# First layers on operands turned on the host, ternary weights in one term, and a pair's first scores issued among the last products of the pair before

## The chip, the core and the metric

The kernel is one program on one core of a Trainium2 chip. Its metric is the device time of one execution in microseconds (us). Three runs of the kernel before took 1691.94, 1692.86 and 1695.71 us, median 1692.86.

The core's engines run side by side, each working off its own queue in the order in which the program wrote it: TensorE (PE: matrix products, with PEld as its loading of weights), VectorE (DVE), ScalarE (ACT), GpSimd (POOL) and SyncE (SP), which issues most transfers. An engine waits at an instruction until semaphores that others raise have reached a value, and nothing behind that instruction passes it. The program is written engine by engine with explicit semaphores, so one list of steps, read by every engine, fixes every queue.

## What is computed

Batch 4, sequence 512, width 512; the context is 512 rows of width 256. The reference, cut to what matters:

```python
# x: (4, 512, 512), ctx: (4, 512, 256); LN is a layer norm without weights, eps 1e-5
q = ctx @ Wq0.T + bq0;  k = ctx @ Wk0.T + bk0                 # (4, 512, 128)
att = softmax(q @ k.T, axis=-1)                               # (4, 512, 512)
x = x + LN(x) @ att.T                                         # layer 0, attention

scale = mean(abs(w0));  w_t = clip(round(w0 / (scale + 1e-10)), -1, 1)
x = x + LN(x) @ (w_t * scale).T + b0                          # layer 0, ternary weights

n = LN(x)                                                     # layer 1, attention
q = n @ Wq; k = ctx @ Wk; v = ctx @ Wv                        # 16 query heads, 8 key heads, width 128
x = x + concat_h(softmax(mask(q_h @ k_h.T / sqrt(128))) @ v_h) @ Wo

n = LN(x)                                                     # layer 1, MLP of width 2048
h = silu(n @ w_gate) * (n @ w_up)
x = x + keep_2_largest_of_4(h) @ w_down
```

## The kernel before, in words

**Precision.** TensorE multiplies in a reduced format (`F32R`). To keep the accuracy of f32, each operand is kept as two halves: the high half, rounded by ScalarE, and the low half, what is left of the value, taken by VectorE (from PSUM) or GpSimd (from SBUF). One product is then three matmuls of 128x512: high by high, high by low, low by high (`three`, `products`, L562 to L567).

**Pairs and stages.** The batch of 4 is worked off as two pairs; a pair holds its two batches `b` in SBUF. The loop over pairs (`run`, L347) repeats one list of steps: `first_layers_order()` (layer 0 and the start of layer 1), `group_order` for 8 groups of two heads, the last of them by `last_group_order()`, and `mlp_order` for 4 chunks of the hidden width.

**Steps that the change touches.** A step is a tuple such as `("XM", b, i)`; `i` is one of 4 tiles of 128 rows.

- CT: the context, 128 x 512 at a time, turned by four 128x128 transposes on TensorE, then split into halves. XT: the same for a normalized `x`; AT: for the softmax of layer 0; WT: for the ternary weights. Each of these tiles goes through one of two PSUM banks (ring "t"), ScalarE takes the high half (L788), VectorE the low one (L858), and only then is the bank free.
- K0, Q0: projections for the scores of layer 0. E: one tile of scores, 3 matmuls; VectorE adds a mask of zeros and takes the minimum (L959, the scores are negated), ScalarE takes the exponential (L772), VectorE a reciprocal, and GpSimd multiplies by it (RS, L522).
- LN_STATS: mean and variance of a tile; the fourth also aggregates and has GpSimd compute the reciprocal deviation (L503, L505). LN: VectorE writes `xn` from `x` (L911).
- XM: 12 matmuls, LN(x) by the turned softmax; VectorE adds the result to `x` (L975). FC: 12 matmuls with the two halves of the ternary weights.
- W0_SUM, TERNARY: ScalarE sums |w0| (L791), a matmul with ones (L618) spreads the sum over the partitions, VectorE and GpSimd form the ternary weights times their scale.
- In the last group: Y, the output projection, 6 matmuls a tile through the one bank 7; LN and XT for the MLP; WP, the splits of MLP weights (ScalarE L824, GpSimd L527).
- In the MLP: GU, 24 matmuls; CMP and KEEP, the choice of 2 of 4 on VectorE; HALVES, the split of `h` (ScalarE L839, GpSimd L532); DN, 12 matmuls a tile, added to `x` by VectorE and then stored by SP.

At the end of a pair the list runs KEEP, HALVES(1), DN(0, 0..3), DN(1, 0..3); the next pair begins with its loads of context and `x`, after the stores.

## Time and profile before

| | |
|---|---|
| runs, median (lowest to highest) | 1692.86 us (1691.94 to 1695.71) |
| the profiled execution, its time | 1694.44 us |
| its span in the profile | 1692.7 us |
| mean granted TensorE clock | 0.989 of full |
| TensorE busy | 1630.7 us, 96% of the span, 7784 matmuls and transposes |
| PEld, VectorE, ScalarE, GpSimd busy | 79%, 60%, 43%, 35% |
| DMA | 59.43 MB, mean 35 GB/s |

Busy shares are means over the span. In 40 slices of 42 us, TensorE shows 9 tenths or more in most; the first slice shows 5, and one at the end of the first pair 7. A matmul overlaps the next, so its length in the profile (mean 390 to 409 ns for 128x512) isn't the time it takes of the engine: that is read from the distance between starts. Where a row is a run of instructions (`x24`), its start is that of the first. A bracket at a row's end is the time the engine sat idle before it and what ended that.

### The profile page before, as it was taken

What the parts mean: (1) busy time and instruction counts of PE and PEld (TensorE: products, weight loads), DVE (VectorE), ACT (ScalarE), POOL (GpSimd) and SP (SyncE); (2) the same over time, 40 slices, a digit from 0 to 9 for tenths busy, and PEclk for the clock granted to TensorE, in tenths of its full rate; (3) what the DMA queues carried; (4) which work ended last, traced back from release to release, by engine and by line L of the source; (5) the groups of instructions that cost most, each with busy time, mean ns of one, the idle gap of its engine ahead of it and who ended that gap; (6) DMA issues with size and microseconds to landing.
All of it is one profiled execution on the core that took longest, in us unless ns stands there. A gap on an engine that the chain in (4) does not pass through costs nothing.

```text
span 1692.7 us, 25591 instructions
## 1 busy us (share of the span) xinstructions
PE 1630.7 (96%) x7784; PEld 1334.9 (79%) x7784; DVE 1020.5 (60%) x2174; ACT 734.9 (43%) x1443; POOL 593.9 (35%) x546
## 2 busy tenths in 40 slices
PE   5999999999999899999979999999999998999998
PEld 4777888888888778888757788888888886788886
DVE  6876666666666655436378766666666666644543
ACT  4335555555555342332242455555555553323321
POOL 1434323332332353543314233233323332544532
PEclk9999999999999999999989999999999999999999
DMA  4001001100000210210130001010100011202201
GB/s 146 1 20 32 29 4 31 31 13 19 31 12 1 88 52 24 74 59 4 57 104 1 19 32 32 0 31 31 31 0 31 12 38 51 75 2 73 62 1 50
DMA packets 35151, 59.43 MB, mean 35 GB/s; under 512 B 2432, under 2 KB 19584, under 8 KB 35072
## 3 DMA queue, kind: packets, MB, share of 16 engines
q1 hardware_dynamic: 34000, 55.32, 10.2%
q0 software_dynamic: 544, 2.10, 0.4%
q10 hardware_dynamic: 528, 1.05, 0.2%
q8 instruction: 38, 0.62, 0.1%
q14 instruction: 41, 0.34, 0.1%
HBM read 54.26 MB, written 4.19 MB: 35 GB/s over the span
## 4 chain that ended last, share of the span: by engine, by line
PE 58%; issue 23%; POOL 11%; DVE 5%; ACT 2%; DMA 0%; POOLq 0%; DVEq 0%; ACTq 0%
PE bank L566 39%; PE bank L694 10%; PE bank L584 8%; POOL area L527 5%; POOL area L532 5%; PE bank L731 1%; DVE area L858 1%; ACT area L788 1%; DVE xn L911 1%; DVE prob L959 1%; POOL x L516 1%; ACT area L824 1%; POOL rstd L505 0%; DMA prob<-in_ctx 0%; DVE bn L898 0%
## 5 line engine op out<-in xcount | busy, mean ns | idle before, releaser
L566 PE MATMUL bank<-area 128*128 128x512 f32 x1968 | 539.3, 409 | 6.5 <-DVE area L942 2.4
L566 PE MATMUL bank<-xt,area 128*128 128x512 f32 x2304 | 537.5, 390 | 5.2 <-DVE xt L858 5.2
L566 PEld LDWEIGHTS bank<-xt,area 128*128 128x128 f32 x2304 | 431.7, 188 | 95.9 <-issue 6.4
L566 PEld LDWEIGHTS bank<-area 128*128 128x128 f32 x1968 | 350.4, 191 | 69.7 <-issue 7.3
L858 DVE TENSOR_TENSOR area<-bank,area 128x512 fp32r<-128x512 f32 x416 | 282.5, 688 | 182.9 <-ACT area L788 177.7
L522 POOL TENSOR_SCALAR prob<-prob,srec,any_valid 128x512 f32<-128x512 f32 x272 | 208.5, 772 | 516.0 <-DVE srec L965 514.7
L772 ACT ACTIVATE prob<-prob,smin 128x512 f32<-128x512 f32 x272 | 196.6, 723 | 211.9 <-DVE smin L959 211.9
L527 POOL TENSOR_TENSOR area<-raw,area 128x512 fp32r<-128x512 f32 (+2 forms) x144 | 221.0, 1551 | 165.7 <-ACT area L824 165.4
L788 ACT ACTIVATE area<-bank 128x512 fp32r<-128x512 f32 x320 | 186.7, 588 | 116.0 <-PE bank L584 115.9
L694 PE MATMUL bank<-area 128*128 128x512 f32 x768 | 219.3, 395 | 3.2 <-DVE area L858 3.2
L983 DVE TENSOR_TENSOR prob<-bank,xn 128x512 f32<-128x512 f32 x64 | 44.3, 692 | 259.8 <-ACT xn L828 257.3
L532 POOL TENSOR_TENSOR area<-prob,area 128x512 fp32r<-128x512 f32 x64 | 110.8, 1763 | 226.5 <-ACT area L839 226.5
L584 PE MATMUL bank<-ident,prob 128*128 128x128 f32 x1152 | 175.0, 276 | 15.7 <-DVE area L858 6.1
L959 DVE CUSTOM_DVE_ANT_0 prob<-bank,mask_add 128x512 f32<-128x512 f32 x272 | 183.8, 678 | 6.8 <-PE bank L566 6.4
L584 PEld LDWEIGHTS bank<-ident,prob 128*128 128x128 f32 x1152 | 143.2, 142 | 56.1 <-DVE area L858 10.2
L731 PE MATMUL bank<-area 128*128 128x512 f32 x768 | 178.6, 390 | 1.5 <-POOL area L532 1.5
L694 PEld LDWEIGHTS bank<-area 128*128 128x128 f32 x768 | 142.1, 188 | 39.8 <-DVE area L858 10.5
L731 PEld LDWEIGHTS bank<-area 128*128 128x128 f32 x768 | 143.5, 188 | 34.3 <-POOL area L532 4.2
L975 DVE TENSOR_TENSOR x<-bank,x 128x512 f32<-128x512 f32 x224 | 149.5, 685 | 30.2 <-PE bank L731 19.3
L828 ACT ACTIVATE xn<-bank 128x512 f32<-128x512 f32 x64 | 38.2, 596 | 238.4 <-PE bank L566 238.4
L949 DVE SCALAR_TENSOR_TENSOR area<-bank,area 128x512 fp32r<-128x512 f32 x64 | 44.3, 691 | 139.1 <-ACT area L801 139.1
L801 ACT ACTIVATE area<-bank 128x512 fp32r<-128x512 f32 x96 | 57.1, 594 | 137.0 <-PE bank L566 136.9
(73 smaller groups left out, 1100.7 us busy)
## 6 DMA issues: line engine op xcount, KB each, us to landing
raw<-in_L_ffn_w_gate_up SPq DMA_DIRECT2D x32, 512.0 KB, 3.4
raw<-in_L_xattn_Wq SPq DMA_DIRECT2D x16, 512.0 KB, 3.9
raw<-in_L_xattn_Wo SPq DMA_DIRECT2D x16, 512.0 KB, 3.6
raw<-in_L_ffn_w_down SPq DMA_DIRECT2D x16, 512.0 KB, 3.8
x<-in_x SPq DMA_DIRECT2D x4, 1024.0 KB, 9.0
out<-x SPq DMA_DIRECT2D x8, 512.0 KB, 3.0
prob<-in_ctx POOLq DMA_DIRECT2D x2, 1024.0 KB, 7.0
raw<-in_L_xattn_Wk SPq DMA_DIRECT2D x16, 128.0 KB, 2.2
```

The lines of the kernel that those rows point to most:

```text
L522: pool.tensor_scalar(prob[:, u, i, :], prob[:, u, i, :], srec[:, u, i:i + 1], any_valid[:, b:b + 1], ALU.mult, ALU.mult).then_inc(norm_don ...
L527: pool.tensor_tensor(dst[1], src, dst[0].bitcast(F32), ALU.subtract)\
L532: pool.tensor_tensor(h_t[1][:, e[1], r], h_f[:, r, :], h_t[0][:, e[1], r].bitcast(F32), ALU.subtract).then_inc(h_split, 1)
L566: last = nc.tensor.matmul(dst, w, m, start=i == 0, stop=i == len(ops) - 1)
L584: last = nc.tensor.transpose(tr_ps[n % 2][:, i * P:(i + 1) * P], src(i), ident[:, :])
L694: last = nc.tensor.matmul(o_ps[:, :], w, m, start=(j, k) == (0, 0), stop=(j, k) == (NT - 1, 2))
L731: last = nc.tensor.matmul(bank[RINGS["yf"][at["yf"] % 4]][:, :], w, v, start=(k, m) == (0, 0), stop=(k, m) == (NR - 1, 2))
L772: nc.scalar.activation(prob[:, u, i, :], prob[:, u, i, :], ACT.Exp, bias=smin[:, u, i:i + 1], scale=-1.0, accum_out=ssum[:, u, i:i + 1]).t ...
L788: nc.scalar.activation(dst[0], src, ACT.Copy).then_inc(hi_done, 1)
L858: V.tensor_tensor(dst[1], src, dst[0].bitcast(F32), ALU.subtract).then_inc(bump, amount)
L959: V.tensor_tensor_reduce(out=prob[:, u, i, :], in0=score_ps[at["s"] % 2][:, :], in1=mask_add[:, b, :], scale=1.0, scalar=MIN_START, op0=AL ...
L975: V.tensor_tensor(x[:, b, i, :], bank[RINGS[ring][n % SLOTS[ring]]][:, :], x[:, b, i, :], ALU.add)\
```

## The change

What it does, part by part:

1. **Operands turned on the host.** `x`, the context, Wq0, Wk0 and w0 come a second time or only in the layout that TensorE needs (columns on the partitions). The transposes CT, the first XT, WT and those of the setup go. In their place stand CTS (a batch's context, 128x1024, split by ScalarE and, in pair 0, VectorE; in pair 1, GpSimd) and XS (half of a batch's `x`, 128x1024, split by ScalarE and GpSimd): 2 and 4 a pair. They pass through the three slots of `raw`.
2. **Layer 0's norm taken out of the product.** Since a row of the softmax sums to one, LN(x) @ att.T is rstd * (x @ att.T) - mean * rstd. XM multiplies raw `x`; VectorE adds rstd times the result to `x`; the step XP (ScalarE) has added `nmr`, which is -mean * rstd, to `x` before. GpSimd computes `nmr` with two more small instructions a batch and norm.
3. **Scores of layer 0** (E) get a ring "e" of 4 banks, a minimum by VectorE straight from PSUM, and an exponential by ScalarE from PSUM; RE is their scaling on GpSimd. No mask of zeros is written.
4. **Ternary weights as one term.** w0 holds -1, 0 or 1, exact in one half, for both pairs (computed once, in pair 0), and `scale` is applied by VectorE after the product. FC is 8 matmuls instead of 12.
5. **LN on ScalarE** everywhere, not on VectorE.
6. **The pairs cross.** The loop over pairs is written out twice. `crossing_order()` puts K0, Q0 and E of pair 1 among DN(1, ..) of pair 0, with CTS and XS at their side. SP stores and loads `x` batch by batch in between.
7. **Last group:** the last four Y of batch 1 (YL) use banks 7 and 6 in turn; the list is in another order.
8. Waits of the first product of a step are taken term by term; the weights of a group come in one transfer, not three.

The order below is that of the built programs, engine by engine: line, operation, result and operands, shape, count; names are those of the program (`wqk` the weights of K0 and Q0, `w` the ternary weights, `bank` PSUM).

TensorE, from the last chunk of pair 0 to its end, before (the loop over pairs branches back after it; L731 is DN):

```order
L566 MATMUL bank<-xt,area 128x512 x96
L724 REGISTER_ALU
L731 MATMUL bank<-area 128x512 x51
L728 REGISTER_ALU
L731 MATMUL bank<-area 128x512 x3
L728 REGISTER_ALU
L731 MATMUL bank<-area 128x512 x3
L728 REGISTER_ALU
L731 MATMUL bank<-area 128x512 x39
```

The same place after, L797 is DN, `wqk` K0 and Q0, the groups of 6 are two tiles of E, and the last row is AT(0):

```order
L797 MATMUL bank<-area 128x512 x48
L635 MATMUL bank<-area,wqk 128x512 x24
L797 MATMUL bank<-area 128x512 x12
L635 MATMUL bank<-area 128x512 x6
L797 MATMUL bank<-area 128x512 x12
L635 MATMUL bank<-area 128x512 x6
L797 MATMUL bank<-area 128x512 x12
L635 MATMUL bank<-area 128x512 x6
L797 MATMUL bank<-area 128x512 x12
L635 MATMUL bank<-area 128x512 x6
L654 MATMUL bank<-ident,prob 128x128 x16
```

The eight tiles of DN stood in one piece with three waits inside the first; now four of them stand between K0, Q0 and E of the next pair.

ScalarE in the first layers, before, around the sum over |w0| (L791), with L772 the exponentials and L788 AT and XT:

```order
L772 ACTIVATE prob,ssum<-prob,smin 128x512
L787 REGISTER_ALU
L788 ACTIVATE area<-bank 128x512
L787 REGISTER_ALU
L788 ACTIVATE area<-bank 128x512
L791 ACTIVATE prob,small<-w_raw 128x2048
L771 REGISTER_ALU
L772 ACTIVATE prob,ssum<-prob,smin 128x512
```

After, pair 0, where L858 is AT(1), L878 LN(0), L870 XP(1), L861 the sum, and the last rows WK, WV and XT(0):

```order
L858 ACTIVATE area<-bank 128x512 x4
L878 ACTIVATE xn<-x,nmr,rstd 128x512 x4
L870 ACTIVATE x<-x,nmr 128x512 x4
L861 ACTIVATE prob,small<-xn 128x2048
L908 ACTIVATE area<-raw 128x256 x2
L858 ACTIVATE xt<-bank 128x512 x4
```

TensorE after, at the same place (L692 is the matmul that waits for the sum, the row ahead of it XM(0, 3) and XM(1, 0), L654 AT and XT):

```order
L635 MATMUL bank<-area,xt 128x512 x24
L654 MATMUL bank<-ident,prob 128x128 x8
L635 MATMUL bank<-area,xt 128x512 x12
L654 MATMUL bank<-ident,prob 128x128 x8
L635 MATMUL bank<-area,xt 128x512 x24
L692 MATMUL bank<-small,ones 128x1
L635 MATMUL bank<-area,xt 128x512 x24
L654 MATMUL bank<-ident,xn 128x128 x8
```

The sum stood behind exponentials and one transpose tile; it now stands behind two sets of four tiles on ScalarE, and on TensorE behind the first XM of batch 1.

TensorE, last group into the MLP, before (L694 attention by values, `xn` XT, L566 `area` Y, `xt` GU):

```order
L694 MATMUL bank<-area 128x512 x3
L632 REGISTER_ALU
L584 MATMUL bank<-ident,xn 128x128 x8
L560 REGISTER_ALU
L556 REGISTER_ALU
L566 MATMUL bank<-area 128x512 x6
L556 REGISTER_ALU
L584 MATMUL bank<-ident,xn 128x128 x4
L556 REGISTER_ALU
L584 MATMUL bank<-ident,xn 128x128 x4
L556 REGISTER_ALU
L566 MATMUL bank<-area 128x512 x6
```

After (L760 attention by values, L635 `area` YL):

```order
L654 MATMUL bank<-ident,prob 128x128 x4
L760 MATMUL bank<-area 128x512 x6
L635 MATMUL bank<-area 128x512 x18
L654 MATMUL bank<-ident,xn 128x128 x8
L635 MATMUL bank<-area 128x512 x6
L654 MATMUL bank<-ident,xn 128x128 x8
L635 MATMUL bank<-xt,area 128x512 x48
L654 MATMUL bank<-ident,xn 128x128 x8
```

Three tiles of YL now stand ahead of XT(0), none before.

The diff, cut to its core:

```diff
+def scores_order(b):
+
+    return [("K0", b), ("Q0", b)], tiles("E", b), tiles("RE", b)
...
+def opening_order():
...
+        ("CTS", 0), ("CTS", 1), *k0, *k1, e0[0], e0[1], e0[2], r0[0], e0[3], r0[1], ("XS", 0, 0, 2), e1[0], r0[2],
...
+def crossing_order():
...
+        ("CTS", 0), ("CTS", 1), ("HALVES", 1), *dn[0], ("XS", 0, 0, 2), ("XS", 0, 1, 0), *k0, *k1,
+        dn[1][0], e0[0], e0[1], dn[1][1], r0[0], e0[2], r0[1], e0[3], ("XS", 1, 0, 1), dn[1][2], r0[2], e1[0], r0[3], e1[1],
...
-        ct[0][0], ct[0][1], ct[1][0], ("NO_MASK",), ("K0", 0), ("Q0", 0), ct[1][1], e[0][0], st[0][0], e[0][1],
...
+        ("MASK",), xm[0][3], st[0][3], *st[1], ("LN", 0), ("XP", 1), xm[1][0], *ternary[0:1], ("BIAS", 0), st[1][0],
+        xm[1][1], *ternary[1:], st[1][1], xm[1][2], ("WK",), ("WV",), st[1][2], xt[0][0], xt[0][1], xm[1][3], st[1][3],
...
-            with eng.Fori(0, PAIRS) as pair:
-                outer = cnt.loop(pair, PER_PAIR)
-                steps(first_layers_order() + group_order(True), pair)
+            for pair in range(PAIRS):
+                steps(opening_order() if pair == 0 else crossing_order(), pair)
+                steps(first_layers_order(pair == 0) + group_order(True), pair)
...
-                steps(mlp_order(False, True), pair)
...
+                steps(mlp_order(False, True, pair < PAIRS - 1), pair)
...
+                    sp.wait_ge(ctx_split, 2 * pair + 1)
+                    load_xt(pair, 0, 1, 0)
+                    for half in range(2):
+                        store_x(pair - 1, 0, half)
+                    sp.wait_ge(stored[0], 32 * pair)
+                    load_x(pair, 0)
...
+                        pool.tensor_scalar(nmr[:, b], mv[:, b, :, 0], -1.0, None, ALU.mult).then_inc(rstd_done, 1)
...
+                        pool.tensor_tensor(nmr[:, b], nmr[:, b], rstd[:, b], ALU.mult).then_inc(rstd_done, 1)
...
+                        pool.tensor_scalar(w0_flag[:, i, :], w0_raw[:, i, :], ncut, None, ALU.is_lt).then_inc(flagged, 1)
...
+                        if op == "RE":
+                            pool.tensor_scalar(prob[:, u, i, :], prob[:, u, i, :], srec[:, u, i:i + 1], None, ALU.mult)\
+                                .then_inc(norm_done, 1)
...
+            def terms_ready(b, j):
+                ready("t", made["at", b, j])
+                pe.wait_ge(piece_split, cnt.value("fw", made["xs", b, j // 2]))
...
-                            ready("t", made["w0"])
...
+                        for j in range(KD):
+                            if i == 0:
+                                ready("t", made["xt", b, j])
+                            for k in range(2):
+                                last = nc.tensor.matmul(bank[RINGS["z"][at["z"] % 4]][:, :],
+                                                        xt_b[b][k][:, j, i * P:(i + 1) * P], w0[:, j, :],
...
+                        ring = "y" if op == "Y" else "yl"
...
+                    if op == "E":
+                        act.wait_ge(min_done, cnt.value("min", k + 1))
+                        act.wait_ge(h_split, cnt.value("hs", cnt.n.get("hs", 0) + NR))
+                        nc.scalar.activation(prob[:, u, i, :], bank[RINGS["e"][n % 4]][:, :], ACT.Exp,
+                                             bias=smin[:, u, i:i + 1], scale=-1.0, accum_out=ssum[:, u, i:i + 1])\
+                            .then_inc(taken["e"], 1)
...
+                    elif op == "XP":
+                        b = e[1]
+                        act.wait_ge(rstd_done, cnt.value("rstd", made["rstd", b]))
+                        for i in range(NT):
+                            nc.scalar.activation(x[:, b, i, :], x[:, b, i, :], ACT.Identity, bias=nmr[:, b, i:i + 1])\
+                                .then_inc(shifted, 1)
+                    elif op == "LN":
+                        b = e[1]
+                        act.wait_ge(rstd_done, cnt.value("rstd", made["rstd", b]))
+                        if b == 1 and "tern" in made:
+                            act.wait_ge(ternary_done, cnt.value("tern", made.pop("tern")))
+                        for i in range(NT):
+                            nc.scalar.activation(xn[:, b, i, :], x[:, b, i, :], ACT.Identity, bias=nmr[:, b, i:i + 1],
+                                                 scale=rstd[:, b, i:i + 1]).then_inc(xn_done, 1)
                     elif op in ("K0", "Q0"):
...
-                    elif op == "LN":
-                        b = e[1]
-                        dve.wait_ge(rstd_done, cnt.value("rstd", made["rstd", b]))
-                        for i in range(NT):
-                            V.tensor_scalar(xn[:, b, i, :], x[:, b, i, :], mv[:, b, i, 0:1], rstd[:, b, i:i + 1],
...
+                        V.scalar_tensor_tensor(w0[:, i, :], w0_raw[:, i, :], cut, w0_flag[:, i, :], ALU.is_gt,
+                                               ALU.subtract).then_inc(ternary_done, 1)
...
+                        V.tensor_reduce(smin[:, b, i:i + 1], bank[RINGS["e"][at["e"] % 4]][:, :], AX_X, ALU.min)\
+                            .then_inc(min_done, 1)
...
+                            scale = rstd[:, b, i:i + 1] if op == "XM" else scale0
+                            V.scalar_tensor_tensor(x[:, b, i, :], src, scale, x[:, b, i, :], ALU.mult, ALU.add)\
+                                .then_inc(taken[ring], 1)
...
+        "x_cols": cols(np.asarray(inputs["x"]).swapaxes(1, 2), KD),
+        "ctx_cols": cols(np.asarray(inputs["ctx_1024"]).swapaxes(1, 2), KC),
...
+        "L0_ffn_weight_cols": cols(np.asarray(inputs["L0_ffn_weight"]).T, KD),
```

## Rows read from the trace of the kernel before

**Rows 1.** Windows: stretch, length, PE, PEld, DVE, ACT, POOL busy, PEclk, DMA share, GB/s.
```profile
0.00:120.40 120.40, 99.20 (x471) 78.90 (x472) 91.18 (x209) 43.88 (x83) 38.48 (x49) 0.96 0.18 59
660.00:680.00 20.00, 20.00 (x90) 16.57 (x89) 11.85 (x20) 5.95 (x10) 6.98 (x5) 1.00 0.00 1
560.00:580.00 20.00, 14.48 (x63) 11.14 (x62) 15.48 (x23) 8.11 (x12) 7.82 (x5) 0.83 0.34 105
```

**Rows 2.** Timeline of TensorE, first layers of pair 0: start, length, what, idle before.
```profile
66.19 5.70 PE L566 MATMUL bank<-area,xt 128*128 128x512 f32 x24
71.85 1.25 PE L584 MATMUL bank<-ident,xn 128*128 128x128 f32 x8
75.71 1.03 PE L584 MATMUL bank<-ident,xn 128*128 128x128 f32 x8
...
105.85 2.88 PE L566 MATMUL bank<-xt,area 128*128 128x512 f32 x12
108.57 1.52 PE L566 MATMUL bank<-area 128*128 128x512 f32 x6
...
120.39 0.60 PE L584 MATMUL bank<-ident,prob 128*128 128x128 f32 x4
```

**Rows 3.** Timeline of TensorE: pair 0's last products, and pair 1's first attention transpose.
```profile
824.99 11.97 PE L731 MATMUL bank<-area 128*128 128x512 f32 x51
...
839.65 9.14 PE L731 MATMUL bank<-area 128*128 128x512 f32 x39 [0.27 <-POOL area L532]
...
960.11 0.60 PE L584 MATMUL bank<-ident,prob 128*128 128x128 f32 x4
```

**Rows 4.** Timeline of TensorE, pair 0, last group into MLP.
```profile
565.24 0.96 PE L694 MATMUL bank<-area 128*128 128x512 f32 x3 [0.16 <-DVE area L858]
570.91 1.97 PE L584 MATMUL bank<-ident,xn 128*128 128x128 f32 x8 [4.71 <-DVE xn L911]
...
575.24 1.38 PE L584 MATMUL bank<-ident,xn 128*128 128x128 f32 x8
...
578.38 5.71 PE L566 MATMUL bank<-xt,area 128*128 128x512 f32 x24 [0.37 <-DVE xt L858]
...
607.24 17.98 PE L566 MATMUL bank<-xt,area 128*128 128x512 f32 x78 [2.22 <-DVE xt L858]
```

**Rows 5.** Timeline of VectorE: aggregation and normalization at 38, normalization at 565.
```profile
38.02 0.37 DVE L904 BATCH_NORM_AGGREGATE mv<-bn 128x2 f32<-128x6 f32 x4
...
40.12 1.91 DVE L911 TENSOR_SCALAR xn<-x,mv,rstd 128x512 f32<-128x512 f32 x4
...
565.10 5.75 DVE L911 TENSOR_SCALAR xn<-x,mv,rstd 128x512 f32<-128x512 f32 x4
```

**Rows 6.** Timeline of GpSimd beside the latter: two splits of weights.
```profile
564.80 4.85 POOL L527 TENSOR_TENSOR area<-raw,area 128x1024 fp32r<-128x1024 f32 x2
```

**Rows 7.** Groups of ScalarE by form: what, count | busy, mean ns | idle before.
```profile
L772 ACT ACTIVATE prob<-prob,smin 128x512 f32<-128x512 f32 x272 | 196.6, 723 | 211.9 <-DVE smin L959 211.9
...
L824 ACT ACTIVATE area<-raw 128x1024 fp32r<-128x1024 f32 x48 | 49.9, 1053 | 13.5 <-DMA raw<-in_L_ffn_w_gate_up 13.4
...
L791 ACT ACTIVATE prob<-w_raw 128x2048 f32<-128x2048 f32 x2 | 3.8, 1904 | 0.0
```

**Rows 8.** The same of GpSimd.
```profile
L522 POOL TENSOR_SCALAR prob<-prob,srec,any_valid 128x512 f32<-128x512 f32 x272 | 208.5, 772 | 516.0 <-DVE srec L965 514.7
L527 POOL TENSOR_TENSOR area<-raw,area 128x1024 fp32r<-128x1024 f32 x48 | 116.8, 2445 | 55.5 <-ACT area L824 55.2
```

**Rows 9.** The same of VectorE: the low half of a transposed tile.
```profile
L858 DVE TENSOR_TENSOR area<-bank,area 128x512 fp32r<-128x512 f32 x416 | 282.5, 688 | 182.9 <-ACT area L788 177.7 <-ACT area L809 3.6 <-ACT area L801 1.5
```

**Rows 10.** Timeline of GpSimd at pair 0's end: low halves of h.
```profile
832.71 6.89 POOL L532 TENSOR_TENSOR area<-prob,area 128x512 fp32r<-128x512 f32 x4 [13.87 <-ACT area L839]
```

**Rows 11.** The page's DMA issues: what, size, median us from issue to landing.
```profile
raw<-in_L_ffn_w_gate_up SPq DMA_DIRECT2D x32, 512.0 KB, 3.4
...
prob<-in_ctx POOLq DMA_DIRECT2D x2, 1024.0 KB, 7.0
```

594 lines of the change are left out of this document (313 added, 281 removed), and 9 rows, old and new, of the table MOVES.

## The prediction

> **What bounds the kernel now.** I read the windows first. In the MLP TensorE is the bound with nothing to spare: 90 matmuls in 20 us, 222 ns each, clock 1.00, while VectorE is busy for 11.85 us [rows 1]. The layers 0 are another matter: 0 to 120.4 us holds 99.20 us of PE, at a mean clock of 0.96, beside 91.18 us of VectorE, and 560 to 580 only 14.48 us at 0.83 [rows 1]. So two things can save time: work taken off TensorE where it is full, and waits of TensorE where it is not. The timeline of TensorE then gives a price for each kind of work and the landmarks. 24 matmuls of XM go from 66.19 to 71.85, 236 ns each; 12 of a projection from 105.85 to 108.57, 227 ns; 8 transposes and 12 matmuls from 71.85 to 75.71, of which 2.83 are the matmuls, so 129 ns a transpose [rows 2]. The first group's first transpose stands at 120.39 in pair 0 and at 960.11 in pair 1 [rows 2, 3]; pair 0's last product ends at 839.65 + 9.14 = 848.8 [rows 3]. Layers 0 thus take 120.4 us and 111.3 us.
>
> **The work that goes.** FC loses 4 of 12 matmuls in 16 tiles: 64 x 0.236 = 15.1 us. Transposes: 32 of CT, 64 of the first XT, 32 of WT, 4 of the setup, 132 x 0.129 = 17.0 us. That alone is 32 us and needs no timing luck. The rest must come from waits, so I lay out both first stages.
>
> **The tail that both share.** From the end of XM(0, 0) to the first group, TensorE has 84 matmuls of XM and 64 of FC (148 x 0.236 = 34.9), 60 of K, Q, V and S (13.6), and 84 transposes (10.8): 59.3 us. Does it run without waits? The tightest places are the norms. From the aggregation's start at 38.02 to the normalization's at 40.12 it is 2.1 us [rows 5]; two more small GpSimd operations make that an estimated 2.6. Add VectorE's sum and statistics ahead (2 x 0.69), and four ScalarE normalizations. The trace has none; ScalarE's exponential from SBUF, 723 ns, and the split of 1024 columns, 1053 ns [rows 7], bound one between 0.53 (half of the latter) and 0.72; I take 0.62, 2.5 for four. The chain is 6.6 us. Cover after FC(0, 3): XT(1, 2..3), K(1), three FC of 8: 1.0 + 1.4 + 5.7 = 8.1. After FC(1, 3): 1.0 + 2.7 + 1.4 + 1.4 + 0.5 = 7.0. Both hold, the second by 0.4, so I allow 1 us a pair.
>
> **Pair 0, opening.** A context half of 512 KB lands 3.4 us after issue where 512 KB are alone, against 7.0 for 1 MB from POOL's queue [rows 11]. Third on SP's queue, issued near 1.8 behind 256 KB, it lands at about 6. ScalarE splits it (1.05 [rows 7]), VectorE takes the low half (2 x 0.69 [rows 9]): K0 starts near 9. 24 matmuls at a clock that is not yet high, with two banks, end near 15.5; the eight E then go on. AT(0) waits for GpSimd, whose queue has RE, RE, XS, RE, RE from about 18.8: 4 x 0.772 + 2.445 [rows 8] plus gaps, so AT(0) starts near 25, its four tiles take until 30 (two banks, ScalarE and VectorE 1.3 us a tile, low clock), and XM(0, 0) ends near 34. XS(0, 1), 2.4 us more of GpSimd, is done at 28, in time for its third term. 34 + 59.3 + 1 = 94.3.
>
> **Pair 0, the new wait.** TensorE reaches the matmul on the sum of |w0| after XM(1, 0). The order shows what ScalarE has ahead of that sum: LN(0) and XP(1), eight tiles, the second four behind batch 1's own statistics. Count from the end of XM(0, 3): sum and statistics 1.4; batch 1's four statistics and aggregation until about 4.8; GpSimd's four small ones until 6.8; XP(1) 2.5, until 9.4; the sum 1.904 [rows 7], until 11.5. TensorE has only XM(1, 0), 2.8, to do. It idles 8.7 us. And the clock: after the 4.71 us of idleness at 566, 8 transposes and 6 matmuls took 570.91 to 575.24, 4.33 us instead of 1.03 + 1.36 [rows 4], in a window at 0.83. That is 1.9 us on top; with the idle 10.6. Behind the waiting matmul stands XM(1, 1..3), and all later work of the core behind that. The first group begins at 94.3 + 10.6 = 104.9 instead of 120.4: **15.5 us** gained. Were LN and XP as fast as 0.53, the wait would be 0.7 shorter; were VectorE or GpSimd late with batch 1's norm, longer by as much as they are late.
>
> **Pair 1, the crossing.** GU(1, 3) ends at 825 and DN runs from 824.99 [rows 3]. CTS on GpSimd takes 2 x 2.445, from about 828.3 to 833.2; the halves of h stood at 832.71 and took 6.89 [rows 10], now 833.2 to 840.1. TensorE meanwhile has DN(0, 0..3), 10.9 us to 835.9, then 24 matmuls of K0 and Q0, 5.4 us, and 1 us for two banks: 842.3. DN(1) is then ready, so the four waits of before are covered. 48 matmuls of DN and 24 of E take 16.2: 858.5. AT(0) needs RE(0, 3): GpSimd does XS, XS, RE, RE, XS, RE, RE from 840.1, 3 x 2.445 + 4 x 0.772 = 10.4, to 851, in time. AT(0) and XM(0, 0) until 865.5, then 59.3 + 1: 925.8 instead of 960.1: **34.3 us**. The store and reload of `x` lie beside it: SP stores batch 0 from 836.5; 512 KB took 3.4 us and 1 MB 7.0 [rows 11], so the new `x` is there near 847, and XP(0) needs it at 861.
>
> **Last groups.** LN(0) on VectorE ran 5.75 us at 565 beside two splits on GpSimd of 4.85, where it took 1.91 without them [rows 5, 6]. TensorE idled 4.71 and paid 1.9 for the clock; later it waited 2.22 for the low halves of XT(1), which stood on VectorE behind the MLP's comparisons [rows 4]. Now ScalarE normalizes in 2.5, three YL (4.1 us) stand before XT(0), and XT(1) comes between GU(0, 1) and GU(0, 3). All 8.8 us can go; ScalarE must also take the last attention tile and a split, so I count 8: twice **8 us**.
>
> **The Trainium skill** has a rule on the former. In "SBUF — State Buffer", section "Who interferes with whom", the pair of ports that VectorE and GpSimd share is an exclusive lock: the later one is blocked for the whole instruction, and ScalarE never waits. The trace agrees as to LN: 5.75 us against 1.91. The same rule speaks against the crossing: a VectorE instruction with two inputs in SBUF blocks or is blocked too, and CTS now runs on GpSimd beside the comparisons of KEEP. By the row, nothing ran on GpSimd there and I left the comparisons as they are; by the rule, the halves of h come some us later, which is the second rival.
>
> **Sum.** 15.5 + 34.3 + 16 = 65.8. The profiled execution took 1694.44, with a span of 1692.7: 1628.6 and 1626.9. The median of the runs is 1.6 below that execution: 1692.86 - 65.8 = 1627.
>
> **Rivals.** (a) *The wait for the sum is short*, since XP(1) is quick or TensorE comes later than I think: up to 10.6 less, 1617. For it: my opening is reckoned early, and a later XM(0, 3) leaves batch 1's statistics done before. Against it: the order puts them behind XM(0, 3) on VectorE. (b) *GpSimd is the bound of the crossing and of the opening.* It has 8.1 us to spare in the crossing (851 against 858.5), less the delay of the halves; in the opening none. If comparisons and splits block each other for 5 us, DN(1) starts 4 us late with the clock's 1.9 on top, and AT(0) of pair 0 comes 4 later: 1637; with small waits in the norms, 2 us each at six places, 1649. For it: 91.18 us of VectorE in this stage before. Against it: VectorE loses 12 low halves and 24 normalizations a pair in this stage, and most of the ternary arithmetic. (c) *The last groups gain nothing*, because ScalarE, with LN in its queue, holds up the copies of XT and the splits: 1643. For it: four tiles in one piece ahead of others. Against it: 8.11 of 20 us busy there. (d) *Slower*: the pair's list is now written out twice, so each engine reads its instructions of pair 1 fresh, in more code. Before, the body was read twice too, at over 800 us distance. If each of the some 7700 instructions of TensorE, in straight code, cost 9 ns more, the 65.8 us would be gone; at 20 ns it is 1692.9 + 88 = 1781. Against it: the MLP holds 222 ns a matmul.
>
> **Numbers.** Forecast as it stands 0.45; (a) 0.17, (b) 0.23, (c) 0.13, (d) 0.02. Its own range is 1619 to 1636. The range of 8 in 10 reaches to (a) and over (b): 1611 to 1649. What this kernel's measurement can tell from no change is about 0.2%, 3.4 us. All but (d) lie far below: faster 0.97, same 0.01, slower 0.02.
>
> **What would show it.** In TensorE's timeline 33 sets of four transposes fewer, and 8 matmuls a tile of FC, at 0.236 each. An idle time of 8 to 10 us before the matmul on ones, put to ScalarE's sum, once, and a clock of 0.8 behind it. The first group's first transpose near 105 in pair 0, and pair 0's last product ending near 834 (857 by the crossing, less 15.5 and 8). No idle time over 1 us from GU(1, 3) of pair 0 to AT(0). Before XT(0) in both last groups less than 1 us. The forecast is wrong if AT(0) of pair 0 starts after 32, if DN(1) waits over 3 us for the halves, or if the tail from XM(0, 0) takes over 64 us beside the sum's wait.

## The result, and the profile after

Four runs of the changed kernel took 1643.4 to 1646.31 us, median 1644.67, beside 1693.88 of the kernel before (four runs now; the three known earlier had 1692.86): ratio 0.971, 95% interval 0.9693 to 0.9727. That is 49 us faster; 66 were forecast. The profiled execution took 1644.99 us with a span of 1643.2, against 1692.7.

TensorE's landmarks divide the gain of the span. The first group's first transpose in pair 0 went from 120.39 [rows 2] to 112.63, 7.8 us earlier. The stretch to the first product of DN shrank from 704.60 to 696.04, 8.6. From there to the first group of pair 1 it was 135.12 [rows 3] and is 110.70, 24.4. The rest took 732.6 and takes 723.8, 8.8.

The two stages by the windows, as [rows 1]: busy time of each engine, mean granted clock, transfers. The two shorter windows are parts of the crossing and of the last group, and are read further down.

```profile
0.00:112.60 112.60, 84.11 (x370) 66.03 (x370) 69.23 (x152) 55.41 (x96) 56.88 (x64) 0.91 0.23 81
808.70:919.40 110.70, 100.40 (x466) 81.06 (x464) 79.55 (x152) 56.62 (x99) 62.12 (x58) 0.95 0.21 73
819.50:832.00 12.50, 8.18 (x25) 6.21 (x25) 7.74 (x14) 6.23 (x9) 11.32 (x6) 0.73 0.44 147
...
554.00:567.00 13.00, 11.84 (x62) 9.05 (x60) 8.71 (x18) 7.60 (x12) 4.09 (x5) 1.00 0.25 82
```

Pair 0's layers hold 84.11 us of TensorE instead of 99.20, but at a mean clock of 0.91, not 0.96, and VectorE fell from 91.18 to 69.23 us. In this stage no engine is busy for more than three quarters of the time: what sets its length is a chain of waits.

TensorE's timeline of pair 0, each row a start, a length and a run of instructions, with the idle time before it and its releaser:

```profile
29.04 1.97 PE L654 MATMUL bank<-ident,prob 128*128 128x128 f32 x8 [5.26 <-POOL prob L586]
...
61.85 0.58 PE L692 MATMUL bank<-small,ones 128*128 128x1 f32 x2 [9.73 <-ACT prob L861]
62.30 8.22 PE L635 MATMUL bank<-area,xt 128*128 128x512 f32 x24
70.36 1.03 PE L654 MATMUL bank<-ident,xn 128*128 128x128 f32 x8
...
112.63 0.66 PE L654 MATMUL bank<-ident,prob 128*128 128x128 f32 x4 [0.59 <-POOL prob L589]
```

AT(0) waits 5.26 us for GpSimd; the matmul on ones (L692) waits 9.73 for ScalarE's sum (L861); the 24 matmuls behind it take 8.06 us (70.36 - 62.30) where [rows 2] had 5.66, so the slow clock costs 2.4 (the mean granted clock from 62.3 to 70.4 us is 0.67 of full).

What stands before the sum on ScalarE, and what GpSimd does before AT(0) (L586 is RE, with one XS between):

```profile
54.53 2.93 ACT L878 ACTIVATE xn<-x,nmr,rstd 128x512 f32<-128x512 f32 x4 [7.18 <-POOL nmr L564]
57.37 2.54 ACT L870 ACTIVATE x<-x,nmr 128x512 f32<-128x512 f32 x4
59.82 1.89 ACT L861 ACTIVATE prob<-xn 128x2048 f32<-128x2048 f32 x1
```

The timeline of GpSimd in the same run:

```profile
20.46 3.12 POOL L586 TENSOR_SCALAR prob<-prob,srec 128x512 f32<-128x512 f32 x2 [18.81 <-DVE srec L1043]
...
25.89 3.10 POOL L586 TENSOR_SCALAR prob<-prob,srec 128x512 f32<-128x512 f32 x2
```

ScalarE has LN(0) and XP(1), then the sum, as the prediction had it. But RE on GpSimd takes 1.56 us a tile. The groups of GpSimd by form (busy us, mean ns of one, idle time before):

```profile
L589 POOL TENSOR_SCALAR prob<-prob,srec,any_valid 128x512 f32<-128x512 f32 x256 | 195.6, 769 | 505.4 <-DVE srec L1043 504.1
L586 POOL TENSOR_SCALAR prob<-prob,srec 128x512 f32<-128x512 f32 x16 | 24.9, 1566 | 26.7 <-DVE srec L1043 26.7
L569 POOL TENSOR_SCALAR prob<-xn,small 128x512 f32<-128x512 f32 x4 | 6.2, 1566 | 0.6 <-DVE small L996 0.6
```

The same tile, the same scaling: with two operations (L589, RS of the groups) 769 ns, the price that the prediction gave to RE [rows 8]; with one (L586) 1566.

The crossing, TensorE (L797 DN, the first `wqk` K0 and Q0 of batch 0, the second of batch 1, L654 AT(0)):

```profile
808.67 11.04 PE L797 MATMUL bank<-area 128*128 128x512 f32 x48
819.55 2.88 PE L635 MATMUL bank<-area,wqk 128*128 128x512 f32 x12
826.75 5.46 PE L635 MATMUL bank<-area,wqk 128*128 128x512 f32 x12 [4.32 <-DVE area L1010]
...
848.71 1.09 PE L654 MATMUL bank<-ident,prob 128*128 128x128 f32 x8
852.72 1.97 PE L654 MATMUL bank<-ident,prob 128*128 128x128 f32 x8 [2.92 <-DVE area L942]
...
919.37 0.66 PE L654 MATMUL bank<-ident,prob 128*128 128x128 f32 x4 [0.59 <-POOL prob L589]
```

DN(0) runs 11.04 us without a wait, where before there were three of 0.2 to 0.3 us [rows 3]; new is one of 4.32 before batch 1's K0, with matmuls at 437 ns behind it: 12 took 5.25 us (826.75 to 832.00) instead of 2.7, at a mean granted clock of 0.50, the lower of TensorE's two levels; the window from 819.5 to 832 above has 0.73. VectorE, ScalarE and GpSimd there (L1090 to L1118 comparisons and KEEP, L908 and L594 CTS and XS, L923 and L599 HALVES, L884 and L1010 the copies of K0 and Q0):

```profile
812.11 3.96 DVE L1090 TENSOR_TENSOR xn<-prob 128x1536 bf16<-128x1536 f32 x1
816.10 2.50 DVE L1100 TENSOR_TENSOR xn<-xn 128x512 bf16<-128x512 bf16 x1
...
825.85 1.41 DVE L1010 SCALAR_TENSOR_TENSOR area<-bank,small,area 128x512 fp32r<-128x512 f32 x2 [0.77 <-ACT area L884]
```

The timeline of ScalarE in the same run:

```profile
823.26 1.99 ACT L908 ACTIVATE xt<-raw 128x1024 fp32r<-128x1024 f32 x2
825.15 1.24 ACT L884 ACTIVATE area<-bank,small 128x512 fp32r<-128x512 f32 x2
```

The timeline of GpSimd in the same run:

```profile
811.95 6.37 POOL L594 TENSOR_TENSOR area<-raw,area 128x1024 fp32r<-128x1024 f32 x2 [9.43 <-ACT area L908]
820.68 6.83 POOL L599 TENSOR_TENSOR area<-prob,area 128x512 fp32r<-128x512 f32 x4 [2.36 <-ACT area L923]
```

CTS takes 6.37 us instead of 4.9, and beside it the comparison over 1536 columns (L1090) takes 3.96 us and the next instruction 2.50. The same two in the kernel before, VectorE:

```profile
828.42 1.75 DVE L1005 TENSOR_TENSOR xn<-prob 128x1536 bf16<-128x1536 f32 x1
830.21 0.42 DVE L1015 TENSOR_TENSOR xn<-xn 128x512 bf16<-128x512 bf16 x1
```

So HALVES come 4.3 us later, XS follows them on ScalarE, and TensorE's first bank of K0 is copied at 825.15, though it was full near 821.

The last group, TensorE and the normalization that used to stand on VectorE [rows 4, 5]:

```profile
559.60 3.72 PE L635 MATMUL bank<-area 128*128 128x512 f32 x15 [0.72 <-DVE area L942]
563.16 1.03 PE L654 MATMUL bank<-ident,xn 128*128 128x128 f32 x8
...
566.30 11.18 PE L635 MATMUL bank<-xt,area 128*128 128x512 f32 x48
```

The timeline of ScalarE in the same run:

```profile
558.72 2.92 ACT L878 ACTIVATE xn<-x,nmr,rstd 128x512 f32<-128x512 f32 x4
```

TensorE goes from the last YL into XT(0) at 563.16 without a wait: the 4.71 us of idle time and the slow clock behind it are gone (1.00 from 554 to 567, where 560 to 580 had 0.83 [rows 1]).

### The profile page after: what moved, and what is told of

It is laid out like the page before. It is cut to its first block, busy times and chain, and to the rows that moved or that the text cites. A ratio compares the mean times of both kernels' runs of the same rounds, so it can differ in the third digit from the quotient of the medians.

```text
span 1643.2 us, 23620 instructions
## 1 busy us (share of the span) xinstructions
PE 1590.6 (97%) x7586; PEld 1303.4 (79%) x7586; DVE 957.7 (58%) x2035; ACT 768.3 (47%) x1484; POOL 631.7 (38%) x582
## 4 chain that ended last, share of the span: by engine, by line
PE 85%; DVE 6%; ACT 4%; issue 2%; POOL 2%; DMA 0%; POOLq 0%; SPq 0%; ACTq 0%; DVEq 0%
PE bank L635 56%; PE bank L760 10%; PE bank L797 9%; PE bank L654 8%; PE bank L729 2%; DVE area L942 1%; ACT area L858 1%; DVE xn L1090 1%; ACT xn L878 1%; ACT area L908 1%; ACT prob L840 1%; DVE prob L1033 1%; POOL xt L594 0%; DVE x L1058 0%; POOL prob L586 0%
## 5 line engine op out<-in xcount | busy, mean ns | idle before, releaser
L635 PE MATMUL bank<-xt,area 128*128 128x512 f32 x2304 | 538.5, 390 | 1.8 <-DVE prob L1068 1.4
L635 PE MATMUL bank<-area 128*128 128x512 f32 x1968 | 530.5, 405 | 2.3 <-DVE area L942 1.4
L635 PEld LDWEIGHTS bank<-xt,area 128*128 128x128 f32 x2304 | 431.2, 188 | 92.8 <-DVE prob L1068 2.2
L635 PEld LDWEIGHTS bank<-area 128*128 128x128 f32 x1968 | 347.3, 189 | 64.8 <-DVE area L942 2.3
L589 POOL TENSOR_SCALAR prob<-prob,srec,any_valid 128x512 f32<-128x512 f32 x256 | 195.6, 769 | 505.4 <-DVE srec L1043 504.1
L942 DVE TENSOR_TENSOR area<-bank,area 128x512 fp32r<-128x512 f32 x400 | 272.2, 689 | 187.0 <-ACT area L858 178.3
L594 POOL TENSOR_TENSOR area<-raw,area 128x512 fp32r<-128x512 f32 (+2 forms) x146 | 228.0, 1581 | 170.0 <-ACT area L908 169.7
L840 ACT ACTIVATE prob<-prob,smin 128x512 f32<-128x512 f32 x256 | 185.0, 723 | 194.1 <-DVE smin L1033 194.1
L760 PE MATMUL bank<-area 128*128 128x512 f32 x768 | 219.0, 394 | 3.1 <-DVE area L942 3.1
L858 ACT ACTIVATE area<-bank 128x512 fp32r<-128x512 f32 x304 | 177.1, 588 | 95.6 <-PE bank L654 95.5
L599 POOL TENSOR_TENSOR area<-prob,area 128x512 fp32r<-128x512 f32 x64 | 110.7, 1760 | 226.5 <-ACT area L923 226.5
L797 PE MATMUL bank<-area 128*128 128x512 f32 x768 | 178.2, 390 | 0.8 <-POOL area L599 0.8
L654 PE MATMUL bank<-ident,prob 128*128 128x128 f32 x1088 | 164.5, 276 | 14.4 <-POOL prob L586 6.5
L654 PEld LDWEIGHTS bank<-ident,prob 128*128 128x128 f32 x1088 | 135.8, 142 | 51.9 <-POOL prob L586 7.9
L1033 DVE CUSTOM_DVE_ANT_0 prob<-bank,mask_add 128x512 f32<-128x512 f32 x256 | 173.0, 678 | 2.6 <-PE bank L635 2.4
L760 PEld LDWEIGHTS bank<-area 128*128 128x128 f32 x768 | 142.0, 188 | 39.8 <-DVE area L942 10.6
L797 PEld LDWEIGHTS bank<-area 128*128 128x128 f32 x768 | 144.1, 188 | 32.3 <-POOL area L599 2.1
L1061 DVE TENSOR_TENSOR x<-bank,x 128x512 f32<-128x512 f32 x192 | 128.3, 688 | 22.0 <-PE bank L797 17.0
L889 ACT ACTIVATE area<-bank 128x512 fp32r<-128x512 f32 x96 | 57.1, 595 | 131.1 <-PE bank L635 131.1
```

Of the source, the lines that this page charges most:

```text
L589: pool.tensor_scalar(prob[:, u, i, :], prob[:, u, i, :], srec[:, u, i:i + 1], any_valid[:, b:b + 1], ALU.mult, ALU.mult).then_inc(norm_don ...
L594: pool.tensor_tensor(dst[1], src, dst[0].bitcast(F32), ALU.subtract)\
L599: pool.tensor_tensor(h_t[1][:, e[1], r], h_f[:, r, :], h_t[0][:, e[1], r].bitcast(F32), ALU.subtract).then_inc(h_split, 1)
L635: last = nc.tensor.matmul(dst, w, m, start=(k, i) == (0, 0), stop=(k, i) == (len(pairs) - 1, 2))
L654: last = nc.tensor.transpose(tr_ps[n % 2][:, i * P:(i + 1) * P], src(i), ident[:, :])
L760: last = nc.tensor.matmul(o_ps[:, :], w, m, start=(j, k) == (0, 0), stop=(j, k) == (NT - 1, 2))
```

## The experiments

Spans are of profiled executions. "Stage 0" is the first group's first transpose in pair 0 (112.63 in the changed kernel), "crossing" the time from DN(0, 0) to the first group of pair 1 (110.70). All ratios are to the kernel before. The spans of the changed kernel's own four runs lie between 1641.5 and 1644.4 us, so a difference of 2 us between two spans says nothing by itself.

**Is GpSimd's one-operation RE the late start?**

```diff
-pool.tensor_scalar(prob[:, u, i, :], prob[:, u, i, :], srec[:, u, i:i + 1], None, ALU.mult)
+pool.tensor_scalar(prob[:, u, i, :], prob[:, u, i, :], srec[:, u, i:i + 1], ones[:, 0:1], ALU.mult, ALU.mult)
```

> The scaling of layer 0's softmax (RE) on GpSimd multiplies by the reciprocal and then by a column of ones, as RS does with its flag: same result, two operations in one instruction instead of one. Theory A (the opening is bound by GpSimd's queue, and one-operation scalings are the slow form): a tile of RE falls from 1.57 to 0.77 us, AT(0) of pair 0 starts some 3 us earlier (4 of 8 RE and two splits stand before it), the 1.23 us wait before AT(1) goes, in pair 1 little changes; 1644.7 falls by 3 to 6 us, to about 1640. Rival B (the length comes from what runs beside it, not from the form): RE stays at 1.5 us and the time at 1644.7.

Median 1643.85 (1639.78 to 1645.3), ratio 0.9701 [0.9686, 0.9716]; span 1639.2. GpSimd's group of RE:

```profile
L586 POOL TENSOR_SCALAR prob<-prob,srec,ones 128x512 f32<-128x512 f32 x16 | 12.3, 778 | 26.7 <-DVE srec L1044 26.7
```

The timeline of TensorE in the same run:

```profile
25.99 1.79 PE L655 MATMUL bank<-ident,prob 128*128 128x128 f32 x8 [2.32 <-POOL prob L586]
```

RE halves, AT(0) starts 3.05 us earlier with a wait of 2.32 instead of 5.26, the wait of 1.23 before the last tiles of AT(1) is gone, and stage 0 ends at 108.60, 4.0 earlier: theory A by the rows. Of its 3 to 6 us the medians show only 0.8, within the scatter of 5.5 us of this kernel's five runs: the place is shown, its worth by itself only in the trace.

**The sum of |w0| earlier: three tries.** First the sum alone, right behind XM(0, 3):

```diff
-("MASK",), xm[0][3], st[0][3], *st[1], ("LN", 0), ("XP", 1), xm[1][0], *ternary[0:1], ("BIAS", 0), st[1][0],
+("MASK",), xm[0][3], *ternary[0:1], st[0][3], *st[1], ("LN", 0), ("XP", 1), xm[1][0], ("BIAS", 0), st[1][0],
```

> The step of the sum over |w0| moves ahead of batch 0's last statistics, so on ScalarE it stands directly behind AT(1) and before LN(0) and XP(1), and on TensorE behind XM(0, 3). Theory A (the wait of 9.73 us is queueing behind those eight tiles, and the low clock behind it costs 2.4): both go, LN(0) comes no later because ScalarE idles 7 us there; about 11 to 12 us less, 1633. Rival B (batch 1's norm is late in any case and TensorE meets the same wait a step later, at XT(0) or XM's sums): at most 4 us less, 1641.

Median 1646.82 (1645.48 to 1649.13), ratio 0.9721 [0.9707, 0.9734]; span 1647.3, stage 0 at 114.67. TensorE, then GpSimd (L577 BIAS, L569 flags):

```profile
50.24 0.38 PE L692 MATMUL bank<-small,ones 128*128 128x1 f32 x2
...
74.62 1.97 PE L654 MATMUL bank<-ident,xn 128*128 128x128 f32 x8 [11.98 <-DVE xt L942]
```

The timeline of GpSimd in the same run:

```profile
58.87 5.02 POOL L577 TENSOR_TENSOR x<-x,bias 128x512 f32<-128x512 f32 x4 [0.48 <-ACT xn L878]
63.88 6.18 POOL L569 TENSOR_SCALAR prob<-xn,small 128x512 f32<-128x512 f32 x4
```

The wait at L692 is gone and stands again, longer, before XT(0). The sum is ready at 52.7, but the flags stay behind batch 1's norm and BIAS(0) on GpSimd; the ternary tiles on VectorE wait for them one by one, and the low halves of XT(0) stand behind those. The other 2 us of the span are in the crossing, where K0 waited 6.48 with nothing of it edited. So neither theory had the time: A's waits went but came back, and the run is 2 us longer, not up to 4 shorter.

Second, flags and ternary tiles ahead of BIAS(0) as well, the flags with two operations like RE:

```diff
...
-xm[1][0], *ternary[0:1], ("BIAS", 0), st[1][0],
-xm[1][1], *ternary[1:], st[1][1], ...
+xm[1][0], *ternary[1:], ("BIAS", 0), st[1][0],
+xm[1][1], st[1][1], ...
-pool.tensor_scalar(w0_flag[:, i, :], w0_raw[:, i, :], ncut, None, ALU.is_lt)
+pool.tensor_scalar(w0_flag[:, i, :], w0_raw[:, i, :], ncut, ones[:, 0:1], ALU.is_lt, ALU.mult)
```

> The sum of |w0| right behind XM(0, 3) as in the run before, and now also the four flags on GpSimd (with two operations instead of one) and the four ternary tiles on VectorE ahead of BIAS(0) and of XM(1, 1). When the sum alone was moved, TensorE lost its wait of 9.73 us and got one of 11.98 before XT(0), because the flags stayed behind BIAS(0), 5.0 us on GpSimd, and LN(0), and the low halves of XT(0) stood behind the ternary tiles on VectorE. Theory A: that order is the whole cause. Then the wait before XT(0) falls to some 6 us (the transposes at about 69 instead of 74.6), and the first group's first transpose stands near 107 instead of 112.6 of the changed kernel and 114.7 of the sum alone. Theory B: what XT(0) waits for is batch 1's norm (XP(1) frees VectorE's eviction of XM(1, 0) at 59.4 whatever the order), so the wait stays near 10 and the first transpose at 112 or later.

Median 1643.84 (1641.53 to 1647.76), ratio 0.9705 [0.9689, 0.9721]; span 1643.3; XT(0) waits 9.80 us, stage 0 at 113.30. GpSimd's flags in the timeline:

```profile
59.71 8.28 POOL L569 TENSOR_SCALAR prob<-xn,small,ones 128x512 f32<-128x512 f32 x4
```

The numbers are theory B's. Of its cause the trace shows a part: batch 1's norm lets GpSimd begin the flags only at 59.71, right behind the norm's last instruction, though the sum was ready at 54. From there on the flags set the pace, with 8.28 us instead of 6.20. Whether that length was the second operation or VectorE beside it, this run told, with the order of the changed kernel and only the second operation added:

> The four flags on GpSimd, is_lt of w0 against a bound per row, get a second operation, a product with ones; order and all else as in the changed kernel. There the four took 6.20 us with one operation (1.55 each); in the run with them ahead of BIAS(0) and with two operations 8.28, beside the ternary tiles on VectorE. Theory A: two operations are faster than one, as for RE (1566 to 778 ns), and the 8.28 came from the collision with VectorE: now 3.1 to 4 us for four. Theory B: what RE showed holds for a product alone, and is_lt in front costs 2 us a tile: about 8.2 again.

GpSimd's timeline:

```profile
63.34 9.36 POOL L569 TENSOR_SCALAR prob<-xn,small,ones 128x512 f32<-128x512 f32 x4 [0.57 <-DVE small L997]
```

9.36 us for four, in the one execution of this run (1646.08). Theory B, though its 8.2 was too low: a product with a second operation is faster than one alone, a comparison is not.

Third, the sum early, flags (one operation) and ternary tiles behind XT(0, 3):

```diff
-xt[0][2], xt[0][3], ("K", 0), fc[0][0], ...
+xt[0][2], xt[0][3], *ternary[1:], ("K", 0), fc[0][0], ...
```

> The sum of |w0| right behind XM(0, 3), as in the two runs before, but flags and ternary tiles behind XT(0, 3), just ahead of FC(0, 0), which needs them; flags with one operation as in the changed kernel. Theory A (the ternary tiles on VectorE, paced by the flags on GpSimd, stood ahead of the evictions of XM(1) and of the low halves of XT(0)): now the low halves come at about 63, TensorE goes through XT(0), XM(1, 3) and K(0) without a wait over 2 us, and FC(0, 0) waits some 2 to 3 us for the last ternary tile, near 71 to 72 instead of 77.3. The first group's first transpose stands at 107 to 109 instead of 112.6, the span near 1638. Theory B (batch 1's norm and XP(1) set the end whatever the order): XT(0) or FC(0, 0) waits about 10 us again, and the first transpose stands at 112 or later, span 1643.

Median 1644.96 (1644.6 to 1646.04), ratio 0.9712 [0.9699, 0.9726]; span 1644.0. TensorE's timeline:

```profile
64.40 1.25 PE L654 MATMUL bank<-ident,xn 128*128 128x128 f32 x8 [1.63 <-DVE xt L942]
...
75.79 4.55 PE L729 MATMUL bank<-w,xt 128*128 128x512 f32 x10 [8.76 <-DVE w L1002]
```

The timeline of GpSimd in the same run:

```profile
68.69 6.20 POOL L569 TENSOR_SCALAR prob<-xn,small 128x512 f32<-128x512 f32 x4
```

XT(0) waits only 1.63 us, and FC(0, 0) 8.76: GpSimd, now with the norm of batch 1 that follows XM(1, 3) ahead of the flags too, begins them at 68.69. Stage 0 at 113.19, theory B's number. Three orders of the queue gave waits of 11.98 and 9.80 us before XT(0) and of 8.76 before FC(0, 0), beside the 9.73 before L692 of the changed kernel. What the three share is that GpSimd gets to the flags at 60 to 69 though the sum is ready at 53 to 54, and needs 6 to 8 us for them.

**The crossing: collision, or ScalarE's queue?** Two edits, each alone. The context's low halves on VectorE in pair 1 too:

```diff
-elif op in SPLITS and not (op == "CTS" and pair == 0):
+elif op in SPLITS and op != "CTS":
```

> The low halves of pair 1's context are taken by VectorE, behind its comparisons, as in pair 0, instead of by GpSimd beside them. Theory A (the loss in the crossing begins with GpSimd's two subtractions of 6.37 us, which held up VectorE's comparison of 1536 columns to 3.96 us and the next operation to 2.50): comparison back near 1.75, next near 0.42, choice of 2 of 4 done some 4 us earlier, the wait of 4.32 before the second K0 and its low clock gone or below 1; 5 to 7 us less, about 1639. Rival B (the wait is ScalarE's queue, where K0's and Q0's copies stand behind the halves of h and the splits of x, whoever takes the context): under 2 us, 1643.

Median 1643.14 (1641.96 to 1645.36), ratio 0.9705 [0.9692, 0.9718]; span 1641.2. VectorE's timeline:

```profile
812.54 1.75 DVE L1089 TENSOR_TENSOR xn<-prob 128x1536 bf16<-128x1536 f32 x1
814.33 0.42 DVE L1099 TENSOR_TENSOR xn<-xn 128x512 bf16<-128x512 bf16 x1
```

The timeline of ScalarE in the same run:

```profile
823.77 1.06 ACT L908 ACTIVATE xt<-raw 128x1024 fp32r<-128x1024 f32 x1 [3.32 <-DMA raw<-in_x_cols]
```

The timeline of GpSimd in the same run:

```profile
816.83 9.12 POOL L599 TENSOR_TENSOR area<-prob,area 128x512 fp32r<-128x512 f32 x4 [13.87 <-ACT area L923]
```

With GpSimd silent the comparisons are back at 1.75 and 0.42: the collision is shown, as in theory A, but the time is theory B's. Counted from DN(0, 0) the halves come 4.3 us earlier, yet K0's wait only falls from 4.32 to 3.26: ScalarE's second XS waits 3.32 us for the new transfer of `x`, and the copies of K0 stand behind it. Crossing 108.28, 2.4 less.

XS(0) behind K0 and Q0:

```diff
-("CTS", 0), ("CTS", 1), ("HALVES", 1), *dn[0], ("XS", 0, 0, 2), ("XS", 0, 1, 0), *k0, *k1,
+("CTS", 0), ("CTS", 1), ("HALVES", 1), *dn[0], *k0, *k1, ("XS", 0, 0, 2), ("XS", 0, 1, 0),
```

> In the crossing the two splits of batch 0's x stand behind K0 and Q0 of both batches, not ahead of them, so ScalarE copies K0 and Q0 before it splits x. Theory A (GpSimd's lock, see the run before): ScalarE reaches K0 1.9 us earlier, as it did the splits in 1.99 us, and no more; 2 to 3 us less, 1642. Rival B (ScalarE's queue is the whole cause): the wait of 4.32 goes altogether with the clock's 2.5; 6 us less, 1638.5. Against both, the splits now come later for AT(0) and XM(0, 0), which could take 1 to 2 us back.

Median 1643.96 (1642.79 to 1645.93), ratio 0.9708 [0.9695, 0.9721]; span 1641.0, wait 3.46, crossing 108.27: also 2.4, theory A's 2 to 3. ScalarE's queue is a part of the cause and not the whole. Both, with RE of two operations:

> Three edits together: RE with two operations on GpSimd, the context's low halves of pair 1 on VectorE, and XS(0) behind the copies of K0 and Q0. Alone they moved the profiled execution by 4.0 (before the first group of pair 0), 2.4 and 2.4 us (between pair 1's crossing and its first group). Theory A: in the crossing the two edits remove different links, the collision of comparisons and splits, and ScalarE's 2 us of XS ahead of the copies, which in the run with the low halves on VectorE even waited 3.32 us for the transfer of x. Then they add: the wait before the second twelve matmuls of K0 and Q0 falls from 4.32 to about 1.5 us, the stage from DN(0, 0) to the first group from 110.7 to about 106, span near 1634.5. Theory B: behind both is one link that neither removes (VectorE's four residual sums of 2.47 us ahead of its halves of K0): the wait stays near 3 us, the stage near 108.3, span near 1637.

Median 1637.13 (1636.45 to 1637.91), ratio 0.9663 [0.965, 0.9677]; span 1636.1. TensorE's timeline, K0 and Q0 of batch 1:

```profile
820.99 3.01 PE L636 MATMUL bank<-area,wqk 128*128 128x512 f32 x12 [1.23 <-DVE area L1010]
```

The wait is 1.23, DN(1) begins 18.06 us after DN(0) instead of 23.33, and the crossing takes 106.46, 4.2 less: nearly the sum of the two. Of the 5.3 us gained at DN(1), 1.0 are lost again by the end. Theory A's wait and stage held. The span, 1636.1, is nearer to B's 1637 than to A's 1634.5: pair 0's opening, which this run shares with the run of RE alone, came late here. GpSimd began RE at 21.41 instead of 20.34, and stage 0 ended at 109.78 instead of 108.60.

**What the interleaving is worth.** Pair 1's K0, Q0 and E after all of DN:

```diff
-*dn[0], ("XS", 0, 0, 2), ("XS", 0, 1, 0), *k0, *k1,
-dn[1][0], e0[0], e0[1], dn[1][1], r0[0], e0[2], r0[1], e0[3], ...
+*dn[0], *dn[1], ("XS", 0, 0, 2), ("XS", 0, 1, 0), *k0, *k1,
+e0[0], e0[1], e0[2], r0[0], e0[3], r0[1], ...
```

> Pair 1's scores of layers 0 are taken out from among DN(1): all 96 matmuls of DN(0) and DN(1) first, then XS(0), K0, Q0 and the eight E in the order of pair 0's opening. Theory A (the interleaving covers E's chain of minimum, exponential and RE, as it was credited): from K0 on, the second stage has the waits of pair 0's opening, 6.4 us between K0 and AT(0), of which the lost wait for K0's halves (4.32 and 2.5 of slow clock) gives back most: AT(0) within 1 us of 848.7, so the time is the same. Theory B (the crossing's chain is bound by GpSimd: HALVES 6.8, XS 9.6, RE 12.5 us): AT(0) comes over 4 us later than 848.7, since GpSimd's XS and RE wait in a row for K0 at 830.7. Theory C: the block is better by over 3 us, and the interleaving itself cost time.

Median 1651.86 (1651.19 to 1653.38), ratio 0.9754 [0.9741, 0.9767]; span 1650.1, crossing 117.05, 6.4 longer. TensorE's timeline:

```profile
824.44 13.57 PE L797 MATMUL bank<-area 128*128 128x512 f32 x48 [4.25 <-DVE x L1061]
...
856.27 1.97 PE L654 MATMUL bank<-ident,prob 128*128 128x128 f32 x8 [5.24 <-POOL prob L586]
```

Two waits stand there now: 4.25 us before DN(1), whose banks VectorE frees (L1061) only behind the comparisons, and 5.24 before AT(0), for RE. Counted from DN(0, 0), AT(0) comes 7.1 us later: theory B, over 4, though a part of it lies in DN(1)'s wait, which it didn't name.

**LN back on VectorE** (the normalization moved whole, as `subtract` and `mult` in one instruction).

```diff
-nc.scalar.activation(xn[:, b, i, :], x[:, b, i, :], ACT.Identity, bias=nmr[:, b, i:i + 1], scale=rstd[:, b, i:i + 1])
+V.tensor_scalar(xn[:, b, i, :], x[:, b, i, :], mv[:, b, i, 0:1], rstd[:, b, i:i + 1], ALU.subtract, ALU.mult)
```

> The normalizations LN go back from ScalarE to VectorE, all else as in the changed kernel. Theory A (the last groups' 8 us each came from LN leaving VectorE, where it collided with GpSimd's splits): the last groups lose most of it, the four tiles take over 5 us there and TensorE waits 3 to 5 us before XT(0), in both; with small losses in the first layers the time is 8 to 16 us longer than the changed kernel's 1644.7. Theory B (the gain came from the three tiles of YL ahead of XT(0)): the time stays within 3 us, since LN alone is short on VectorE (1.91 us for four, against 2.93 on ScalarE).

Median 1653.99 (1653.31 to 1656.4), ratio 0.9766 [0.9752, 0.9779]; span 1652.2. TensorE's timeline, last group of pair 0:

```profile
569.47 1.25 PE L654 MATMUL bank<-ident,xn 128*128 128x128 f32 x8 [0.49 <-DVE xt L934]
```

The timeline of VectorE in the same run:

```profile
564.53 1.91 DVE L983 TENSOR_SCALAR xn<-x,mv,rstd 128x512 f32<-128x512 f32 x4
```

The time is in theory A's range, but not in its place. In the last group four tiles take 1.91 us on VectorE, without a collision, and TensorE waits 0.49 us. From stage 0's end to DN(0, 0) it loses 0.8 us, after pair 1's first group again 0.8; stage 0 loses 3.3 and the crossing 4.1, for the most part in many waits of 0.4 to 0.9 for VectorE.

**The price of a term of FC.** One matmul more per 128 rows of the sum, 64 in all (the first half of `x` by the ternary weights once again, so the product is another).

> Each tile of FC gets one matmul more per 128 rows of its sum (the first half of x against the ternary weights once again), so 64 matmuls more, 32 a pair; the product then is not the reference's. Theory A (TensorE is the bound in the tail of the layers 0): 64 x 0.236 = 15.1 us longer, about 1659.8, the number that the forecast's term rests on. Theory B (the matmuls lie in waits of TensorE for the norms): under half of it, below 1652.

Median 1660.09 (1659.46 to 1660.29), ratio 0.9799 [0.9784, 0.9814]. 15.4 us by the medians, 15.0 by the spans, 0.234 us a matmul by the latter: theory A.

**All together, flags on VectorE.** The three edits of the run at 1637.13, the sum behind XM(0, 3), the flags moved from GpSimd to VectorE, and flags and ternary tiles behind batch 1's statistics (cut to the new part):

```diff
+("MASK",), xm[0][3], *ternary[0:1], st[0][3], *st[1], *ternary[1:], ("LN", 0), ("XP", 1), xm[1][0], ("BIAS", 0), ...
-pool.tensor_scalar(w0_flag[:, i, :], w0_raw[:, i, :], ncut, None, ALU.is_lt).then_inc(flagged, 1)
+for k in range(KD):
+    V.tensor_scalar(w0_flag[:, k, :], w0_raw[:, k, :], ncut, None, ALU.is_lt).then_inc(flagged, 1)
```

> The three edits of the run at 1637.1 (RE with two operations, low halves of the context on VectorE in pair 1, XS(0) behind K0 and Q0), with the sum of |w0| right behind XM(0, 3), and the flags moved from GpSimd to VectorE, flags and ternary tiles standing behind batch 1's statistics, where VectorE was idle for 3.1 us. In the run with the ternary tiles behind XT(0) the last wait was 8.76 us before FC(0, 0), on flags that GpSimd began at 68.7 though the sum was ready at 52.9. Theory A (GpSimd's place for the flags is what made each earlier try of moving the sum end at the same time): no wait of TensorE over 4 us between XM(1, 0) and FC(0, 0); the flags take about 0.5 us each and the tiles 0.75, 4.9 us in all, 1.8 beyond the idle time, so XT(0)'s second pair waits 3 to 4 us; FC(0, 0) starts 10 us earlier than the ternary tiles allowed. The first group's first transpose comes 6 to 7 us before the 109.2 of the run at 1637.1, near 102.5, and the time is 1630 to 1632. Theory B (batch 1's norm sets the end): the first transpose stands within 2 us of 109, and the time at 1636 to 1638.

Median 1628.99 (1627.86 to 1629.61), ratio 0.9612 [0.9598, 0.9625]; span 1627.1. TensorE and VectorE (L998 flags, L1001 ternary tiles):

```profile
62.65 1.97 PE L650 MATMUL bank<-ident,xn 128*128 128x128 f32 x8 [3.70 <-DVE xt L938]
...
101.68 0.66 PE L650 MATMUL bank<-ident,prob 128*128 128x128 f32 x4 [0.59 <-POOL prob L585]
```

The timeline of VectorE in the same run:

```profile
52.52 1.65 DVE L998 TENSOR_SCALAR prob<-xn,small 128x512 f32<-128x512 f32 x4
54.07 3.78 DVE L1001 SCALAR_TENSOR_TENSOR w<-xn,small,prob 128x512 fp32r<-128x512 f32 x4
```

The four flags take 1.65 us, there is one wait of 3.70 at XT(0), FC(0, 0) starts at 66.39 without one, and stage 0 ends at 101.68, 8.1 before the 109.78 of the run at 1637.13 (0.5 of it is AT(0)'s earlier start in this profile, 26.55 against 27.05). The median is 8.1 lower too: theory A, by 1 us better than its 1630. So batch 1's norm doesn't set the end, and the work on the flags in GpSimd's queue was what the three tries kept. Two things moved at once, though: the flags' engine, and the ternary tiles, which now stand ahead of VectorE's sum of XM(1, 0). No run has this order with the flags on GpSimd, so their shares of the 8 us aren't shown. In the second try they stood directly behind batch 1's norm on GpSimd already, though in the slower form. This is the fastest version, 15.7 us below the changed kernel.

## Why the forecast of 1627 was 17.7 us short

The direction and the places were right, and 1644.7 lies in the range of 1611 to 1649, but outside the forecast's own of 1619 to 1636. Of the span, 65.8 us were to go and 49.5 went, 16.3 less. Most of the other 1.4 comes from which executions are compared: the profiled one stood 1.6 above the median before, and 0.3 after.

**The work that goes: right as far as tested.** FC's price was 15.1 us for 64 matmuls and measured 15.0. The 17.0 us of the transposes were not tested by a run of their own. The count agrees: 7586 matmuls and transposes in the profile instead of 7784, 198 fewer, where 64 and 132 make 196.

**Pair 0: 15.5 forecast, 7.8 found.** The end of XM(0, 0) was put at 34 and came near 38, VectorE taking it at 38.08: 3.9 late. The failed step is the price of RE, "4 x 0.772": the row was of RS, with two operations, and RE has one, so the four tiles took 6.2 us (3.12 + 3.10) and not 3.1. GpSimd also began them at 20.46 and not near 18.8, which the gaps allowed for took up in part. AT(0) then started at 29.04 instead of 25; with RE repaired it started at 25.99, and stage 0 ended 4.0 earlier. The new wait was 8.7 forecast and 9.73 found, its clock 1.9 and 2.4: the mechanism was right and its size nearly. What the count of the wait left out is on VectorE: XM(0, 3) ended near 49.3 (46.42 + 12 x 0.236), but VectorE took it at 50.62, being still at the two instructions that prepare the mask (L964 and L966, 48.78 to 50.6). The other 2.3 are small waits of 0.2 to 1.2 us (AT, XT, K, S), 3.3 together, for which 1 was allowed. Without these waits, the sum's and the slow clock, the tail takes 59 us, as it was added up.

**The crossing: 34.3 forecast, 24.4 found.** Set to the common start of DN(0, 0), the second K0 stage was to end at 826.0 and ended at 832.0. The failed step is "24 matmuls of K0 and Q0, 5.4 us, and 1 us for two banks": the banks are emptied by ScalarE behind HALVES and XS, and nothing in the prediction followed ScalarE's queue there. TensorE waited 4.32, and the slow clock took 2.5 more (5.25 for 2.72), 6.8 together, of which 1 was allowed. With both links removed the wait was 1.23, about that 1 us. AT(0) was to start at 842.2 and did at 848.7, 6.5 late; the last 3.4 come between there and the first group, with waits of 2.92 (exponentials ahead of AT's copies on ScalarE) and 1.61.

**Last groups: 16 forecast, 17.3 found.** Size and place held, the reason not, so the agreement is in part luck: with LN on VectorE but the new order, the last groups lose only 0.8 us each. That VectorE's normalization took 5.75 us beside GpSimd's splits before, and 1.91 in the new order, shows that the collision went with the order already. By exclusion the three tiles of YL ahead of XT(0) and the other order carry most of the 8; no run undid those alone, so this stays open. ScalarE's LN pays elsewhere, 7.4 us in the first layers.

**The signs it named.** AT(0) of pair 0 started before 32, and DN(1) did not wait for the halves. The tail of pair 0 took 65.0 us beside the sum's wait, over the 64 named, and 62.6 if the slow clock behind that wait is taken off too. "No idle time over 1 us" from GU(1, 3) to AT(0) did not hold: there were 4.32 before K0 and 2.92 within AT(0).

**Rivals.** (b) comes nearest: it had GpSimd and the collision as causes, 1637 by them, and 1649 with small waits. The collision it took at 5 us was 4.3 by the rows (3.96 - 1.75 and 2.50 - 0.42). By the Trainium skill ("SBUF — State Buffer", "Who interferes with whom") a VectorE instruction with two inputs in SBUF contends with a GpSimd instruction that reads SBUF; the run with GpSimd silent agrees (1.75 and 0.42 us again). What it had wrong is the victim: not DN(1), but K0, through ScalarE. And GpSimd was late in the opening for its own RE, not for a collision. (a), (c) and (d) did not come: the wait for the sum was 9.73, the last groups gained, the MLP holds its pace (90 matmuls in 20 us, at 640 and at 1460).

## What to carry to other kernels

Price an instruction from a row of the same form, number of operations included, and the same engine. Where a transfer from PSUM bank to SBUF stands between two TensorE steps, write out what is queued ahead of the copying engine. A wait that returns with about the same length wherever a step is put hints at something past the order, an engine that all placements share: try moving the work to another engine, not only the step.

## What the runs showed of the hardware that I had not expected

- GpSimd, 128x512, f32, `tensor_scalar`: product alone 1566 ns, product and product 769 to 778; comparison alone 1554 to 1566, comparison and product 2348 in one run (9.36 us for four) and 2077 in another; what separates the two isn't shown. The comparison alone on VectorE took 479 ns, four in a row 1.65 us. The Trainium skill ("GPSIMD Engine Reference", "3.1 Elementwise — side-by-side cycle accounting") has 768 ns as the best case for 512 elements; the form with two products agrees, at 769 to 778.
- The collisions of VectorE and GpSimd are not the same in each profile. In the run with only the sum moved, comparison L1111 began 0.4 us after GpSimd's first half, as in the changed kernel, and took 1.51 us instead of 0.41; the crossing's wait was 6.48 instead of 4.32, with the same instructions at the same distances up to there. The other runs with this crossing have 4.32. Whether the execution or the build makes the difference isn't shown. So 2 us between single executions of these kernels count as an effect only where rows show their place.
